# Plain float32 products in two stages and a convolution in four row tiles, in a vision-tower layer

**Trace summary.** One profiled execution on the slowest core, in us unless ns is written; L12 is line 12 of the kernel. 1 busy time (PEld: TensorE's weight loads), 2 busy tenths in 40 slices (PEclk: granted clock), 3 DMA queues, 4 the chain that ended last, 5 costly groups with the idle time before them and its releaser, 6 DMA issues.

```text
span 1672.1 us, 31550 instructions
## 1 busy us (share of the span) xinstructions
PE 1520.6 (91%) x9964; PEld 1425.8 (85%) x9964; DVE 1174.8 (70%) x2406; ACT 1021.7 (61%) x2326; POOL 738.5 (44%) x891
## 2 busy tenths in 40 slices
PE   5199999999999999969999999999667777999998
PEld 4099999999999999968999999999666666888886
DVE  2368998989999999877777777777111115888887
ACT  0088887777777778766666666666000004777776
POOL 0012333232333332288666666664000005999996
PEclk9599999999999999979999999999899998999999
DMA  5854444444444444246655655654899997999996
GB/s 160 257 188 150 183 183 183 183 172 158 157 155 157 157 167 157 78 138 204 191 181 179 192 184 178 192 187 161 215 229 232 231 227 210 309 310 305 318 311 210
DMA packets 178491, 331.86 MB, mean 198 GB/s; under 512 B 12938, under 2 KB 83566, under 8 KB 176465
## 3 DMA queue, kind: packets, MB, share of 16 engines
q1 hardware_dynamic: 177617, 329.06, 62.2%
q10 hardware_dynamic: 768, 1.48, 0.4%
HBM read 223.17 MB, written 106.63 MB: 197 GB/s over the span
## 4 chain that ended last, share of the span: by engine, by line
PE 80%; DMA 12%; SPq 3%; DVE 2%; POOL 2%; issue 1%; ACT 1%; POOLq 0%; DVEq 0%; ACTq 0%
PE psum L1319 22%; PE psum L1295 17%; PE psum L1283 10%; PE psum L1298 10%; DMA src<-x_proj 9%; PE psum L1432 9%; PE psum L1448 4%; PE psum L1420 3%; PE psum L1336 2%; DMA band<-zeros 1%; PE psum L1384 1%; PE psum L1385 1%; POOL xn L685 1%; SPq L414 1%; SPq L383 1%
## 5 line engine op out<-in xcount | busy, mean ns | idle before, releaser
L1295 PE MATMUL psum<-wf_parts,xT_hi 128*128 128x388 f32 x1568 | 326.6, 350 | 0.8 <-ACT xT_hi L778 0.8
L685 POOL TENSOR_SCALAR xn<-hin 128x192 f32<-128x192 f32 x200 | 238.0, 1201 | 129.6 <-DMA hin<-h_tokens 129.3
L1295 PEld LDWEIGHTS psum<-wf_parts,xT_hi 128*128 128x128 f32 x1568 | 268.1, 190 | 1.2 <-ACT xT_hi L778 1.2
L1005 DVE TENSOR_TENSOR xT_lo<-psum,xT_hi 128x1024 fp32r<-128x1024 f32 x196 | 237.8, 1213 | 33.6 <-ACT xT_hi L778 33.5
L1283 PE MATMUL psum<-ident,patch 128*128 128x128 f32 x1568 | 205.6, 275 | 37.0 <-DVE patch L374 37.0
L778 ACT ACTIVATE xT_hi<-psum 128x1024 fp32r<-128x1024 f32 x196 | 200.9, 1025 | 57.5 <-PE psum L1283 57.5
L1283 PEld LDWEIGHTS psum<-ident,patch 128*128 128x128 f32 x1568 | 171.0, 141 | 39.6 <-issue 37.3
L1298 PE MATMUL psum<-wf_parts,xT_lo 128*128 128x194 f32 x1568 | 203.9, 272 | 0.0
L1298 PEld LDWEIGHTS psum<-wf_parts,xT_lo 128*128 128x128 f32 x1568 | 203.7, 192 | 0.0
L718 POOL TENSOR_TENSOR gy<-gy,Y 128x768 f32<-128x768 f32 x50 | 90.5, 1812 | 210.7 <-DVE coef L1168 210.2
L1432 PE MATMUL psum<-w_out_sb,sh 128*128 128x224 f32 (+1 forms) x800 | 167.9, 355 | 0.1
(11 more groups left out here) (163 smaller groups left out, 3404.5 us busy)
## 6 DMA issues: line engine op xcount, KB each, us to landing
band<-in_x SPq DMA_DIRECT2D x12, 6048.0 KB, 22.1
toep<-padded_filter SPq DMA_DIRECT2D x48, 540.8 KB
gates<-gate SPq DMA_DIRECT2D x50, 448.0 KB, 2.5
gy<-gates SPq DMA_DIRECT2D x50, 448.0 KB, 4.8
hin<-h_tokens SPq DMA_DIRECT2D x50, 390.0 KB, 3.9
hb<-h_tokens SPq DMA_DIRECT2D x50, 390.0 KB, 5.0
x_proj<-proj SPq DMA_DIRECT2D x100, 192.0 KB, 2.1
h_tokens<-htile SPq DMA_DIRECT2D x14, 1365.0 KB, 5.9
```

The source lines that it names most:

```text
L685: ins = nc.gpsimd.tensor_scalar(xn[s][:, q, 0:DIM], hin[s][:, q, 0:DIM], hin[s][:, q, DIM:DIM + 1], hin[s][:, q, DIM + 1:DIM + 2], ALU.sub ...
L1005: nc.vector.tensor_tensor(xT_lo[ww % 2][:, :, :].rearrange("p c b -> p (c b)"), ps[:, k:k + 2, :].rearrange("p k b -> p (k b)"), xT_hi[ww ...
L1295: nc.tensor.matmul(o, hi[:, c, :], wf_parts[:, c, :], start=(c == 0), stop=False)
```

**Old kernel.**

- time, median of 3 runs: 1661.51 us (1654.73 to 1668.87)
- the profiled execution: its time / its span: 1673.97 us / 1672.1 us
- TensorE (PE) busy: 1520.6 us, 91%
- VectorE (DVE) busy: 1174.8 us, 70%
- ScalarE (ACT) busy: 1021.7 us, 61%
- GpSimd (POOL) busy: 738.5 us, 44%
- DMA: moved, mean rate: 331.86 MB, 198 GB/s
- mean granted TensorE clock: 0.973
- chain that ended last: PE 80%, DMA 12%

**Computes.**

```python
h = tokens(x)                                     # 128 images of 224 x 224 x 3
# x and four copies shifted by one pixel (zeros at the edges) are stacked on the channels, cut into
# 14 x 14 patches of 16 x 16 x 15 = 3840 features, normalised over the features
# (eps 1e-3, gamma, beta) and multiplied by W [3840, 192], plus b
h = concatenate([cls_tok, h], axis=1)             # 197 tokens of 192 features
n = layernorm(h)
x_short = depthwise_conv1d(n, w_short, 1) + b_short          # 3 taps
x_proj, z_proj, v1, v2 = split(n @ w_in + b_in, 4)           # w_in [192, 768]
filt = (sin(t * f / F) @ w_filt + b_filt).T                  # [192, 197]
conv = depthwise_conv1d(x_proj, filt, L // 2)[:, :, :L]      # 197 taps over 197 tokens
y = conv * v1 * v2 * silu(z_proj)
h = h + (y + x_short) @ w_out + b_out
h = h + fast_feedforward(layernorm(h), weights_in, weights_out)   # 21 nodes, 10 steps down a tree
```

**Modification.** In the token and the projection stage the operands are no longer split: each product is one plain float32 product. The token stage turns each patch into one of three PSUM pairs; ScalarE copies one half of it to SBUF and VectorE the other, and the products run two patches behind. The layout copies, which VectorE made for 9 patches of 14, are made by GpSimd for 12 and by ScalarE for 2, in five slots. The projection has 2 products where it had 5. The convolution cuts the 197 tokens into 7 blocks of 32 (the last has 5), and each product uses 32 rows of TensorE: four channels of a group lie on the four row blocks, each with a PSUM bank of its own. A block is multiplied only with those outputs that it reaches (130, 162, 194, 197, 167, 135 and 103 columns). The filter table is 32 rows by 228 columns a channel, for all channels at once, and is loaded in 16 transfers during the projection stage; tokens have four slots, and are stored by channel. The loops of this stage and of the projection's transfers are unrolled.

```diff
-COPY_POOL = (4, 8, 13)
-COPY_ACT = (6, 11)
-OWN_DVE = [w for w in range(GRID) if w not in COPY_POOL + COPY_ACT]
+COPY_ACT = (4, 8)
+COPY_POOL = tuple(w for w in range(GRID) if w not in COPY_ACT)
...
-TAP0 = 112
-TAP1 = NTOK - TAP0
-TAP1L = PTOK - TAP0
-HANK = TAP0 + NTOK
...
+ROWS = 32
+KTAPS = -(-NTOK // ROWS)
 GPADW = 424
 CG = 8
 HCG = CG // 2
 NGROUP = DIM // CG
+TAP_N = [min(ROWS, NTOK - ROWS * k) for k in range(KTAPS)]
+TAP_T = [(max(0, SPAD - ROWS * k - (TAP_N[k] - 1)), min(NTOK, SPAD + NTOK - ROWS * k)) for k in range(KTAPS)]
+TAP_FIRST = next(k for k in range(KTAPS) if TAP_T[k] == (0, NTOK))
+TAP_ORDER = [TAP_FIRST] + [k for k in range(KTAPS) if k != TAP_FIRST]
+FILT0 = min(ROWS * k + TAP_T[k][0] for k in range(KTAPS))
+FILTN = max(ROWS * k + TAP_T[k][1] for k in range(KTAPS)) - FILT0
+NSLOT = 4
+YEARLY = 13
 FFREQ = 64
 NODES, NODEX = 21, 32
...
-    proj_scr = dram("x_proj", [PTOK, DIM, NIMG])
+    proj_scr = dram("x_proj", [DIM, ROWS, KTAPS, NIMG])
...
+            def load_filter(n):
+                r, part = n % 4, n // 4
+                tile, g0 = ((toep_a, 0), (toep_b, YEARLY))[part // 2]
+                half = tile[:, :, :].shape[1] // 2
+                u0 = half * (part % 2)
+                shifted = bass.AP(tensor=filt_scr.tensor, offset=(HCG * (2 * g0 + u0) + r) * GPADW + FILT0,
+                                  ap=[[1, ROWS], [HCG * GPADW, half], [1, FILTN]])
+                sp.dma_start(tile[ROWS * r:ROWS * (r + 1), u0:u0 + half, :], shifted).then_inc(toep_loaded, 16)
+
...
-                        dst = proj_scr[bass.ds(QUAD * b, QUAD), hf * HALF:(hf + 1) * HALF, :]
-                        sp.dma_start(dst.rearrange("l d b -> d l b"), proj[p][:, hf, :, :]).then_inc(proj_stored[p], 16)
+                        p0, k = QUAD * b % ROWS, QUAD * b // ROWS
+                        sp.dma_start(proj_scr[hf * HALF:(hf + 1) * HALF, p0:p0 + QUAD, k, :], proj[p][:, hf, :, :]).then_inc(proj_stored[p], 16)
...
+            def load_tokens(g, u):
+
+                s, d0 = g % NSLOT, CG * g + HCG * u
+                sp.dma_start(xin[s][:, u, :, :].rearrange("p k b -> p (k b)"),
+                             proj_scr[d0:d0 + HCG, :, :, :].rearrange("d p k b -> (d p) (k b)")).then_inc(src_loaded[s][u], 16)
+
+            for i in range(NBATCH + 1):
+                step2(i, i % 2, i // 2, lambda d: 0 <= i - d < NBATCH)
+                n = i - LATE_STEPS - 3
+                if 0 <= n < 16:
+                    load_filter(n)
+            n = NBATCH // 2
             for s in range(2):
-                n = NBATCH // 2
+                sp.wait_ge(proj_stored[s], 32 * n)
+            for g in range(NSLOT):
+                for u in range(2):
+                    load_tokens(g, u)
+            for s in range(2):
                 sp.wait_ge(short_stored[s], 32 * n)
-                sp.wait_ge(proj_stored[s], 32 * n)
                 sp.wait_ge(gate_stored[s], 16 * n)
...
-            for g in range(2):
-                for q in range(2):
-                    load_half(g, g, q)
-            with sp.Fori(0, NGROUP // 2 - 1) as j:
-                for s in range(2):
-                    for q in range(2):
-                        hold(sp, conv_in_psum, 4 * j + 2 * s + q + 1)
-                        load_half(2 * j + s + 2, s, q)
+            for g in range(NSLOT, NGROUP):
+                sp.wait_ge(conv_in_psum, g - NSLOT + 1)
+                for u in range(2):
...
+                for ww in range(GRID):
+                    if first and ww == GRID // 2:
+                        pool.wait_ge(band_loaded[s], 16)
+                    if ww in COPY_POOL:
+                        lay_out(nc.gpsimd, GRID * hh + ww, s, ww).then_inc(patch_pool, 1)
+                    if ww == 3 and hh >= 1:
+                        rsqrt_tokens(hh - 1, 1 - s)
+                    if ww == 6 and hh >= 2:
+                        rsqrt_h(hh - 2, s)
+                    if ww in (10, 12):
+                        edge_difs(hh, (ww - 10) // 2)
+                if last:
...
+                    act_e.wait_ge(xT_in_psum, 2 * n + 1)
+                    if n >= NTURN:
+                        act_e.wait_ge(tok_in_psum, n - NTURN + 1)
+                    nc.scalar.activation(xT[n % NTURN][:, 0:NCHUNK // 2, :].rearrange("p c b -> p (c b)"),
+                                         ps[:, 2 * (n % NTURN), :], ACT.Copy).then_inc(xT_act_ready, 1)
...
-                        nc.scalar.activation((xa_hi, xb_pair)[hf][s][:, :], xnT[s][:, hf, 2:2 + QUAD, :], ACT.Copy).then_inc(xn_hi_ready, 1)
-                    nc.scalar.activation(xb_one[s][0:PART[1], :], xnT[s][0:PART[1], 1, 2:2 + QUAD, :], ACT.Copy).then_inc(xb_one_ready, 1)
...
-                    nc.vector.tensor_tensor(xT_lo[ww % 2][:, :, :].rearrange("p c b -> p (c b)"),
-                                            ps[:, k:k + 2, :].rearrange("p k b -> p (k b)"),
-                                            xT_hi[ww % 2][:, :, :].rearrange("p c b -> p (c b)").bitcast(F32),
-                                            ALU.subtract).then_inc(xT_lo_ready, 1)
-                    if not (first and ww == 0):
-                        sum_token(n - 1, s if ww else 1 - s, (ww - 1) % GRID, hh if ww else hh - 1, first)
+                    dve.wait_ge(xT_in_psum, 2 * n + 2)
+                    if n >= NTURN:
+                        dve.wait_ge(tok_in_psum, n - NTURN + 1)
+                    nc.vector.tensor_copy(xT[n % NTURN][:, NCHUNK // 2:, :].rearrange("p c b -> p (c b)"),
+                                          ps[:, 2 * (n % NTURN) + 1, :]).then_inc(xT_dve_ready, 1)
...
-            def sum_token(n, s, ww, hh, first):
-
-                dve.wait_ge(tok_copied, n + 1)
-                nc.vector.tensor_tensor(praw[s][:, ww, :], ps[:, 4 + ww % 2, 0:WCOL], praw[s][:, ww, :], ALU.add).then_inc(tok_summed, 1)
+            def keep_token(n):
+
+                hh, ww = n // GRID, n % GRID
+                dve.wait_ge(tok_in_psum, n + 1)
+                if ww == 0 and hh >= 2:
+                    wait(dve, h_ready, hh - 1)
+                nc.vector.tensor_copy(praw[hh % 2][:, ww, :], ps[:, 6 + n % 2, 0:WCOL]).then_inc(tok_kept, 1)
 
...
-                    for hf, (p0, out_lo) in enumerate(((0, xa_lo), (PART[1], xb_pair))):
-                        dve.wait_ge(xn_hi_ready, 2 * i + hf + 1)
-                        if hf == 0:
-                            wait(dve, proj_in_psum, 2 * i - 2)
-                            wait(dve, zv_in_psum, 4 * i - 4)
-                        nc.vector.tensor_tensor(out_lo[s][p0:128, :], xnT[s][p0:128, hf, 2:2 + QUAD, :].rearrange("p l b -> p (l b)"),
-                                                (xa_hi, xb_pair)[hf][s][p0:128, :].bitcast(F32), ALU.subtract).then_inc(xn_lo_ready, 1)
                     for hf, n in enumerate(PART):
...
+            for g in range(NGROUP):
+                s, h, at = g % 2, g // (NGROUP // 2), CG * g % HALF
+                dve.wait_ge(conv_in_psum, g + 1)
+                v = ps[:, 4 * s + 2:4 * s + 4, 0:2 * NTOK].rearrange("p r (u l) -> p l r u", u=2)[:, ::-1, :, :]
+                dst = Y[:, h, 0:NTOK, at:at + CG].rearrange("p l (u r) -> p l r u", u=2)[:, :, 2:4, :]
+                nc.vector.tensor_copy(dst, v).then_inc(conv_kept_dve, 1)
             leave(dve, 3)
...
             def transposes(n, s, ww, hh, first):
                 if ww in COPY_POOL:
                     pe.wait_ge(patch_pool, len(COPY_POOL) * hh + COPY_POOL.index(ww) + 1)
-                elif ww in COPY_ACT:
+                else:
                     pe.wait_ge(patch_act, len(COPY_ACT) * hh + COPY_ACT.index(ww) + 1)
-                else:
-                    pe.wait_ge(patch_dve, len(OWN_DVE) * hh + OWN_DVE.index(ww) + 1)
-                if not (first and ww < 2):
-                    pe.wait_ge(xT_lo_ready, n - 1)
+                for k in range(2):
+                    if n >= NTURN:
+                        pe.wait_ge((xT_act_ready, xT_dve_ready)[k], n - NTURN + 1)
+                    for c in range(NCHUNK // 2):
+                        at = 128 * (NCHUNK // 2 * k + c)
+                        last = nc.tensor.transpose(ps[:, 2 * (n % NTURN) + k, 128 * c:128 * c + 128],
+                                                   patch[n % NPATCH][:, at:at + 128], ident[:, :])
+                    last.then_inc(xT_in_psum, 1)
+
+            def products(n):
+
+                if n >= 2:
+                    pe.wait_ge(tok_kept, n - 1)
+                pe.wait_ge(xT_act_ready, n + 1)
                 for c in range(NCHUNK):
-                    last = nc.tensor.transpose(ps[:, 2 * (ww % 2) + c // 4, 128 * (c % 4):128 * (c % 4) + 128],
-                                               patch[PATCH_SLOT[ww]][:, 128 * c:128 * c + 128], ident[:, :])
-                last.then_inc(xT_in_psum, 1)
-
-            def products(n, w, first):
-
-                o = ps[:, 4 + w % 2, 0:2 * WCOL]
-                if not (first and w < 2):
 ```

(158 more changed lines are left out.)

159 lines of the change are left out of this document (51 added, 108 removed).

**Outcome.** Change in run time: +8.9%.

The changed kernel takes 1807.2 us (median of 4 runs, 1804.42 to 1807.96) against 1658.12 us before: ratio 1.0887, 95% interval 1.0828 to 1.0945. It is slower, by about 149 us. Ratios, intervals and readings of spread in this document go by fast runs alone; one of the seven later runs of the kernel before, 1678.1 us at a granted clock of 0.961, was a slow one.

A forecast was written before the change was run, and what follows sets the result against it. It took TensorE to bound the token and projection stages, and transfers the old convolution. Its terms gave 1661.5 + 35 + 177 - 90 = 1784 us; it predicted 1785 us, range 1745 to 1835.

The forecast's parts named there:

- The projection's term: Projection stage: 6912 columns a batch plus transposes take 12.6 us against 9.1, so 177 us more over 50 batches.
- The token stage's term: Token stage: a tile takes 3.42 us against 3.22, about 35 to 39 us more; 35 went into the total.
- The copies saved nothing: Token stage: fewer copies on VectorE and ScalarE save nothing on this path.
- The convolution's term: Convolution: filter loaded during projection, four row tiles side by side; stage takes 120 us, about 90 less than before.
- allowance for small pieces and starts: Convolution: small pieces and starts lift the stage from 96 us to 120 us.
- row tiles that run one after another: Convolution: if row tiles did not run side by side, about 355 us for the stage, total near 2015 us.
- The rival for a faster kernel: Projection: two weight loads, not columns, set 0.335 us; 20 products take 6.7 us; total near 1535; faster by over 1%: 0.04.

**Why the prediction was right.**

**Direction and sum.** 1785 us was forecast, 1745 to 1835 as the range, and 1807.2 measured. The main cause of the slowdown is the plain float32 product in the projection stage. One takes 1.69 ns a column of TensorE time. The float32r products that it replaced take 0.46 ns a column, so two plain ones (3.4 ns) are dearer than five split ones (2.3 ns), in a stage in which TensorE is busy 632 of 641 us. With the split products put back in the projection alone the kernel took 1627.8 us, 179 us less. With the products kept and only their type turned to float32r it took 1529.2 us (one execution), 278 us less.

**The projection's term.** The prediction counted 6912 columns a batch at 1.70 ns, plus the transposes, 12.6 us against 9.1, 177 us in all. The trace has 12.53 us a batch and a stage 175 us longer; by the medians the plain products cost 179. The price came from plain products that the kernel before already had, in the convolution and in the last stage.

**The token stage's term was too small.** 35 us were forecast, and 62 measured: the kernel with the new convolution takes 1566.0 us, with the plain token products as well 1627.8. Eight products of 193 columns take 2.63 us, as priced (2.62). What was off is the rest of the tile. The transposes were priced at 0.80 us, the distance to the start of the first split product; eight of them take 0.87 in both kernels, since that first product starts early and its second follows late (0.26 us instead of 0.18). That is 0.08 us a tile, 16 us over 196 tiles. And the old tile was taken as 632.0/196 = 3.22 us, from a stretch that holds the pause at the end of the stage; from tile to tile it takes 3.17, another 10 us. The sum also took 35 where the two tile times gave 39. The three come to 30 us, and the stage outside its even tiles gave 3 back. These 27 us are the main part of the miss; against them the convolution alone gained 95 us by the medians where 90 was forecast.

**The copies saved nothing.** In the token stage VectorE's busy time fell from 553 to 403 us and ScalarE's from 495 to 354; TensorE was busy 619 of 630 us before and 680 of 691 after. Relief on engines that TensorE hardly waits for bought no time.

**The convolution's term.** 90 us less was forecast, with a stage of 120 us: 4.0 us a group for the tokens' transfers, which it put above the products' 3.7, and an allowance for small pieces and starts. The new convolution alone made the kernel 95 us faster by the medians (1566.0 against 1661.5), and the stage went from 206.0 to 100.5 us between the two traces. Its traffic fell from 47.3 MB to 20.4 MB (the tokens of the first four groups, 3.7 MB, come just ahead of it), since the filter arrives during the projection; so the old limit, transfers at a DMA share of 0.99, is gone. The share is 0.69 now, no product waited for a transfer, and a group is bounded by its products. It takes about 3.8 us; 2 x 1088 columns at 1.70 ns are 3.7. The allowance was not needed.

That pace needs the row tiles side by side. With the same products in an order in which neighbours use the same 32 rows, the stage takes 583.0 us, 24 us a group, where the forecast had about 355 for row tiles that run one after another. A factor of 2 of the 6.3 (24/3.8) is the granted clock, 0.50 for that whole stage. The rest, 3.1, is what four row tiles side by side gain: at the same 0.50, four channels take 3.83 us side by side and 12.0 in the other order. The Trainium skill, "TensorE: Matmul & The Clock Gate", section "Part 3: Packing small matmuls — row/col tiling", gives 3.07 times for four row tiles with 512 columns. The figure here is near it for 103 to 197 columns, though the other order is not wholly serial either, as the last section shows.

**The rival for a faster kernel.** It said that two weight loads, and not the columns, set the distance of two plain products; the time would then have ended near 1535 us. The trace denies it: a plain product of 193 columns takes 0.33 us and one of 384 columns 0.645 us, with the same two weight loads of about 0.19 us each. That is about 1.7 ns a column at both widths.

**What stays open.** The old kernel varies from 1648 to 1669 us between its runs, and the kernels with the new convolution that were run more than once by 4 to 9 us. So the new convolution is worth 95 us by the medians and 105.5 between the two traces. The old convolution, which transfers pace, is a likely place, but only one execution of it was traced, so this is argued and not shown. The token stage's 62 us are read from its rows and from two whole kernels; no run separates its plain products from its new copies, but TensorE is busy 680 of 691 us there.

**What to carry to other kernels.**

Price a change of product type by columns and by the distance of starts, from products of that type that the trace already holds, and only then count how many products go away: five at 0.46 ns a column are cheaper than two at 1.69. Bundled changes are to be timed apart; here the convolution's part is worth 95 us, and the two parts beside it cost 62 and 179. Take the time of a step from its own rows and not from a stage's length divided by the count, since that also divides the pauses. Where one kind of product follows another, read on to the second start of the new kind: the first can start early and be paid for after it.

**What was not expected of the hardware.**

A TensorE that is busy without a gap can stay at the lower clock. In the convolution with neighbouring products mostly on the same 32 rows it is busy 100.0 of 100.0 us, and the granted clock stays at 0.50 for all 583 us; the same products on four row blocks side by side bring it back to 1.00 within 8 us of the first one. The lower clock is real and not only recorded: a block of 130 columns takes 0.22 us in the slow stage and 0.11 in the changed kernel after 1430 us. The slow order was executed once. The Trainium skill, "TensorE: Matmul & The Clock Gate", section "Part 1: The HAM clock gate", says that the throttled state is the default and activity releases it. The trace agrees for four row tiles; in the slow order the clock did not come back here, though TensorE did not wait.

So the slow order pays twice, for the order and for the clock: 24 us a group, where 8 x 1088 columns at 1.70 ns would be 14.8. It is less than twice 14.8 because two channels overlap where they meet. The next channel's first product, 197 columns on another row block, starts at 1801.389 us, 0.006 after the 135-column one of the channel before it, whose last three records start after that. In the changed kernel's first half group each channel takes 3.83 us on its row block at this clock; here one channel follows another every 3.00.
